# A mixture-of-experts stage in chunks: all up products, then all down products

### What is the reference?

```python
logits = jnp.einsum('bsd,de->bse', x, gate_w) + gate_b
probs = jax.nn.softmax(logits, axis=-1)
top_probs, top_idx = jax.lax.top_k(probs, 2)
top_probs = top_probs / jnp.sum(top_probs, axis=-1, keepdims=True)
dispatch = jnp.sum(jax.nn.one_hot(top_idx, n_experts, dtype=x.dtype) * top_probs[..., None], axis=-2)
h1 = jnp.einsum('bsd,edh->bseh', x, w1)
h2 = jnp.einsum('bsd,edh->bseh', x, w2)
hidden = jax.nn.silu(h1) * h2
expert_out = jnp.einsum('bseh,eho->bseo', hidden, w3)
return jnp.einsum('bseo,bse->bso', expert_out, dispatch)
```

### What was edited?

PE's loop becomes, for each chunk: `ups` and `other_ups` of all 16 experts, then all 16 `down`. For that all 32 gated states of a chunk are kept: 24 more `hidT` buffers lie in `big`, where attention's tiles were. `BANK1` rotates over four banks, bank 4 among them (the second expert of a chunk waits for the sum's add, since bank 4 held it); a chunk's last turns keep clear of bank 4. `BANK2` rotates over four banks in every chunk. The two late gates run on DVE in one piece after turn 31, and the exponential with its two table loads on ACT after turn 31. PE transposes quarter 6 after the first chunk's down products, and quarter 7 after the up products of expert 16. On SP `spread(1)` moves ahead of the last two `keep`.

```diff
         def dispatchT(r):
-            return bank[5 if r in LATE else 7][0:2 * NE, 128:128 + QC]
+            return bank[5 if r == LATE[0] else 7][0:2 * NE, 128:128 + QC]
-        hidT = [hidden[:, CW * i:CW * i + CW] for i in range(8)]
+        hidT = [hidden[:, CW * i:CW * i + CW] for i in range(8)]\
+            + [big[:, NE * CW + CW * i:NE * CW + CW * i + CW] for i in range(2 * NE - 8)]
-        BANK1 = [6, 4] + [(0, 1, 6)[i % 3] for i in range(TURNS - 2)]
-        BANK2 = [(2, 3, 7)[i % 3] if i < FF else (2, 3, 7, 5)[i % 4] for i in range(TURNS)]
+        BANK1 = [6, 4] + [(0, 1, 6, 4)[i % 4] for i in range(26)] + [6, 0, 1, 6]
+        BANK1 += ([(0, 1, 6, 4)[i % 4] for i in range(28)] + [0, 1, 6, 0]) * (len(CHUNKS) - 1)
+        BANK2 = [(2, 3, 7, 5)[i % 4] for i in range(TURNS)]
...
-            for r in range(NQ // 2, NQ):
+            for r in range(NQ // 2, LATE[0]):
                 keep(r)
-            for j in range(1, len(CHUNKS)):
+            spread(1)
+            for r in LATE:
+                keep(r)
+            for j in range(2, len(CHUNKS)):
                 spread(j)
...
                 after(pe, silu_a, max(turn_before(BANK1, i + b) + 1 for b in range(2)))
+                if expert % NE == 1:
+                    after(pe, add_v, expert // NE)
...
-                for expert in range(0, NE * len(CHUNKS), 2):
-                    if expert == NE:
-                        pe.wait_ge(dt_a, NQ)
-                    if expert:
-                        ups(expert)
-                        other_ups(expert)
-                    ups(expert + 1)
-                    other_ups(expert + 1)
-                    if expert:
-                        down(expert - 2)
-                        down(expert - 1)
-                    if expert + 1 in LATE_STEPS:
-                        dispatch_transposed(LATE_STEPS[expert + 1])
-                down(NE * len(CHUNKS) - 2)
-                down(NE * len(CHUNKS) - 1)
+                for j in range(len(CHUNKS)):
+                    for e in range(NE):
+                        expert = NE * j + e
+                        if expert:
+                            ups(expert)
+                            if expert == NE + 1:
+                                pe.wait_ge(dt_a, NQ)
+                            other_ups(expert)
+                        if expert == NE:
+                            dispatch_transposed(LATE[1])
+                    for e in range(NE):
+                        down(NE * j + e)
+                    if j == 0:
+                        dispatch_transposed(LATE[0])
...
-                        if i % 2 and i // 2 in LATE_STEPS:
-                            dispatch_transposed(LATE_STEPS[i // 2])
-                        if i == LAST_EXP:
+                        if i == FF - 1:
                             act.preload_act_table_set("natural_log_exp_and_others")
                             gate_exponentials(NQ - 1)
                             act.preload_act_table(ACT.Silu)
+                            dispatch_transposed(LATE[0])
+                        if i == FF + 1:
+                            dispatch_transposed(LATE[1])
...
-                    if i and i % 2 == 0 and late:
-                        late.pop(0)()
-                    after(v, down_p, i // 2 - 3)
-                    v.tensor_tensor(hidT[i % 8][:, 0:hi - lo], bank[BANK2[i]][:, 0:hi - lo], sT[i % 4][:, 0:hi - lo], ALU.mult)\
+                    after(v, down_p, i // 2 - NE + 1)
+                    v.tensor_tensor(hidT[i % FF][:, 0:hi - lo], bank[BANK2[i]][:, 0:hi - lo], sT[i % 4][:, 0:hi - lo], ALU.mult)\
                         .then_inc(hid_v, 1)
-                    if i >= FF and i % FF == 3:
-                        add(i // FF - 1)
-                add(len(CHUNKS) - 1)
+                    if i == FF - 1:
+                        for r in LATE:
+                            for part in gating(r):
+                                part()
+                    if i % FF == FF - 1:
+                        add(i // FF)
```

More of the change, by code:

```diff
@@ L308, in program @@
         LATE = [NQ - 2, NQ - 1]
-        LATE_STEPS = {5: NQ - 2, 9: NQ - 1}
-        LAST_EXP = 7
         TURNS = FF * len(CHUNKS)
-        BANK1 = [6, 4] + [(0, 1, 6)[i % 3] for i in range(TURNS - 2)]
-        BANK2 = [(2, 3, 7)[i % 3] if i < FF else (2, 3, 7, 5)[i % 4] for i in range(TURNS)]
+        BANK1 = [6, 4] + [(0, 1, 6, 4)[i % 4] for i in range(26)] + [6, 0, 1, 6]
+        BANK1 += ([(0, 1, 6, 4)[i % 4] for i in range(28)] + [0, 1, 6, 0]) * (len(CHUNKS) - 1)
+        BANK2 = [(2, 3, 7, 5)[i % 4] for i in range(TURNS)]
         def turn_before(banks, i):
@@ L965, in down @@
                         mm = pe.matmul(bank[4][64 * b:64 * b + 64, 0:hi - lo], w3[:, e, :],
-                                       hidT[(2 * expert + b) % 8][:, 0:hi - lo], start=(e == 0), stop=(e == NE - 1))
+                                       hidT[(2 * expert + b) % FF][:, 0:hi - lo], start=(e == 0), stop=(e == NE - 1))
                     mm.then_inc(down_p, 1)
-                for expert in range(0, NE * len(CHUNKS), 2):
-                    if expert == NE:
-                        pe.wait_ge(dt_a, NQ)
-                    if expert:
-                        ups(expert)
-                        other_ups(expert)
-                    ups(expert + 1)
-                    other_ups(expert + 1)
-                    if expert:
-                        down(expert - 2)
-                        down(expert - 1)
-                    if expert + 1 in LATE_STEPS:
-                        dispatch_transposed(LATE_STEPS[expert + 1])
-                down(NE * len(CHUNKS) - 2)
-                down(NE * len(CHUNKS) - 1)
+                for j in range(len(CHUNKS)):
[12 more added lines that the diff above has]
+                        dispatch_transposed(LATE[0])
             pe.wait_ge(params_in, PARAMS)
@@ L1757, in experts @@
             def experts():
-                late = [part for r in LATE for part in gating(r)]
                 def add(j):
```

### Where does the old version spend its time?

One profiled execution on the slowest core, in us unless ns is written; L12 is line 12 of the kernel. 1 busy time (PEld: TensorE's weight loads), 2 busy tenths in 40 slices (PEclk: granted clock), 3 DMA queues, 4 the chain that ended last, 5 costly groups with the idle time before them and its releaser, 6 DMA issues.

```text
span 774.3 us, 11938 instructions
## 1 busy us (share of the span) xinstructions
PE 695.7 (90%) x3858; PEld 329.0 (42%) x3858; DVE 533.5 (69%) x844; ACT 433.4 (56%) x795; POOL 441.6 (57%) x410
## 2 busy tenths in 40 slices
PE   5689999999999997857988888789999999999997
PEld 2344444544545453425566666423333333333332
DVE  3399899989989899584488886494444445444443
ACT  1688777868687875633655654653333333434342
POOL 1388777878787776854776666334344444444440
PEclk9999999999999999776999997999999999999999
DMA  4366564535545444313000000645944533543300
GB/s 132 123 156 156 130 160 127 124 84 132 123 127 125 120 113 100 75 39 78 2 2 4 4 5 5 139 83 105 186 85 107 107 78 83 107 107 84 82 1 20
DMA packets 30061, 70.06 MB, mean 90 GB/s; under 512 B 4564, under 2 KB 20136, under 8 KB 29608
## 3 DMA queue, kind: packets, MB, share of 16 engines
q1 hardware_dynamic: 29688, 68.58, 37.7%
q10 hardware_dynamic: 304, 0.63, 0.2%
HBM read 66.77 MB, written 2.43 MB: 89 GB/s over the span
## 4 chain that ended last, share of the span: by engine, by line
PE 44%; DVE 6%; ACT 3%; issue 1%; DMA 1%; POOL 0%; SPq 0%; DVEq 0%; POOLq 0%; ACTq 0%
PE pair L881 22%; PE pair L965 11%; PE pair L795 3%; ACT big L1254 2%; PE pair L844 2%; PE pair L810 2%; PE pair L858 1%; DMA big<-dispatched 1%; PE pair L762 1%; PE pair L820 1%; PE pair L867 1%; PE pair L873 1%; DVE big L1615 1%; DVE big L1616 1%; DVE big L1623 0%
## 5 line engine op out<-in xcount | busy, mean ns | idle before, releaser
L1772 DVE TENSOR_TENSOR hidden<-pair,tmp 128x502 f32<-128x502 f32 (+1 forms) x192 | 121.6, 675 | 126.9 <-PE pair L881 101.1
L1922 POOL TENSOR_TENSOR hidden<-xs,big 128x502 f32<-128x502 f32 (+1 forms) x96 | 111.8, 1165 | 165.9 <-PE pair L881 143.9
L1321 ACT ACTIVATE tmp<-pair 128x502 f32<-128x502 f32 (+1 forms) x192 | 102.5, 586 | 155.1 <-PE pair L881 155.1
L1948 POOL TENSOR_TENSOR big<-big 94x512 f32<-94x512 f32 (+3 forms) x120 | 89.0, 776 | 44.7 <-DVE big L1676 44.7
L881 PE MATMUL pair<-xs,w 64*128 64x502 f32 (+1 forms) x384 | 106.5, 631 | 0.0
L881 PE MATMUL pair<-hidden,w 64*128 64x502 f32 (+1 forms) x384 | 97.8, 585 | 5.5 <-DVE hidden L1772 3.3
L1466 DVE TENSOR_TENSOR_SCAN pair<-tmp,pair 128x750 f32<-128x750 f32 (+1 forms) x56 | 95.9, 1712 | 8.5 <-ACT tmp L1055 8.2
L1794 POOL TENSOR_TENSOR big<-big,work 128x750 f32<-128x750 f32 (+1 forms) x28 | 45.7, 1634 | 80.2 <-ACT big L1029 80.2
L965 PE MATMUL pair<-hidden,w 128*64 128x502 f32 (+1 forms) x384 | 91.1, 596 | 0.0
L523 PE MATMUL pair<-big,work 128*128 128x512 f32 x112 | 61.5, 631 | 3.7 <-DVE work L1478 3.6
L881 PEld LDWEIGHTS pair<-hidden,w 64*128 64x128 f32 x384 | 36.6, 187 | 51.9 <-issue 46.1
(11 more groups left out here) (199 smaller groups left out, 1221.4 us busy)
## 6 DMA issues: line engine op xcount, KB each, us to landing
big<-dispatched SPq DMA_DIRECT2D x40, 502.0 KB, 6.6
spread<-rowsd SPq DMA_DIRECT2D x48, 375.0 KB, 5.7
spread<-rowsd SPq DMA_DIRECT2D x48, 187.5 KB, 3.4
big<-in_x SPq DMA_DIRECT2D x12, 375.0 KB, 6.3
big<-dispatched SPq DMA_DIRECT2D x8, 498.0 KB, 5.8
spread<-rowsd SPq DMA_DIRECT2D x8, 374.0 KB, 5.4
w<-in_w SPq DMA_DIRECT2D x5, 512.0 KB, 7.1
big<-in_x SPq DMA_DIRECT2D x1, 1500.0 KB, 8.3
```

The costliest lines, as they stand in the source:

```text
L1321: act.activation(sT[i % 4][:, 0:w], bank[BANK1[i]][:, 0:w], ACT.Silu).then_inc(silu_a, 1)
L1772: v.tensor_tensor(hidT[i % 8][:, 0:hi - lo], bank[BANK2[i]][:, 0:hi - lo], sT[i % 4][:, 0:hi - lo], ALU.mult)\
L1922: pool.tensor_tensor(xw[e % 4][:, 0:hi - lo], xs[:, lo:hi], wx[:, e, 0:hi - lo], ALU.mult)\
L1948: ins = eng.tensor_tensor(dst.rearrange("p u (h f) -> p u h f", f=HF)[:, :, :, at:at + m], t[:, :, :, 0:m], t[:, :, :, k:D], ALU.mult)
```

### How long did it take before?

| | |
|---|---|
| median of three runs | 778.7 us (776.71 to 779.01) |
| span of the profiled execution, first to last instruction | 774.3 us |
| start of the first `w2` product | 498.03 us |
| end of the last down product | 769.23 us |
| PE busy over the span | 90% |
| TensorE clock granted, slices 26 to 40 of 40 | 9 tenths or more |

### What was expected?

PE bounds the kernel, losing 0.46 us per two-expert period to changes of kind and SiLU waits. 16.0 + 9.8 - 0.7 = 25.1 off 778.7 (span 774.3 plus 4.4) gives 753.6 us, range 750 to 766.

### Faster or slower?

The edit saved 3.0% of the run time.

The changed kernel takes **751.4 us** (median of four runs, 748.5 to 756.1), the kernel before in the same series 777.7: a ratio of 0.9695, 95% interval 0.9657 to 0.9733, or 26.3 us less. Two further series of the same pair gave 751.7 against 776.8 (ratio 0.9675, 0.9625 to 0.9724) and 750.8 against 775.2 (0.9698, 0.9667 to 0.9728). The forecast was 753.6.

The account below looks back on a forecast made before the run.

Parts of the forecast that it names:

- PE's pace of 0.84 in a long up row: PE's up groups in a row start 0.84 us apart, bounded by 0.84 and 0.94, with weights loaded ahead.
- Chunks 1 to 5, 16.0: Product order in the chunks after the first: 40.8 us each against 44.0, 3.2 gained in each, 16.0 together.
- The first chunk, 9.8: First chunk's down products and quarter 6 transposes end at 539.7 instead of 549.5, a gain of 9.8 us.
- Transposes of quarter 7, 0.7: They now fall into chunk 1: 0.43 plus 0.3 for two changes of kind and late loads, costing 0.7 us.
- The late gates under the down products: 28 DVE steps of 0.32, 9.0 us, hidden under the first chunk's 13.6 of down products with 3 us left.
- The transfers taken at zero: First chunk's dispatch weight transfers on SP's queue: a wait of 0.6 us is the bound, taken as zero.
- The distance from span to median, 4.4, taken as fixed: Median of three runs lies 4.4 us above the profiled span of 774.3; kept fixed, giving 778.7 before the saving.
- Late weights in the long up rows: Rival: every `w1` group in the up rows pays 0.1 us for weights not loaded ahead; 762.5, chance 0.12.
- the wider form: Of the late-weights rival: no up step's load is hidden, 38 us more, 792, slower than before; chance 0.03.
- A slow start or an overrun of the gates: Rival: first chunk keeps its slow start (759.2) or stretched gate steps run past the down products (762); 758 to 764, chance 0.08.
- No step's load hidden: Rival: each step of the up products pays for its weight load, 64 x 6 x 0.1 = 38 us; 792, chance 0.03.
- Gated states and POOL's products shutting each other out: Rival: DVE's gated states and POOL's products never overlap in an up part, 7.3 us more per chunk; 798, chance 0.03.

Follow-up runs that it names:

- the run again: The changed kernel run once more with nothing edited, beside the first three variants: 751.7 us.
- the experiment with three banks: Changed kernel with `BANK1`, for the `w1` groups, rotating over three banks as before: 758.9 us, +7.2 against the changed kernel.
- with three banks it is back: Changed kernel with `BANK2`, for the `w2` groups, on three banks in the first chunk only: 755.6 us, +4.8 against the changed kernel.
- the gates between the experts: Changed kernel with the late gates in pieces between the first six experts' gated states, table loads and exponential behind turn 7: 759.8 us, +8.1.
- Behind the add: Changed kernel with the late gates on DVE moved behind the first chunk's add, uncovered by down products: 760.4 us, +8.7.
- the kernel with four experts up and four down: Changed kernel with `BANK1` on three banks and each chunk in four parts, four experts' up products, then their down products: 771.4 us, +20.7.
- the order with `w2` on four banks: Changed kernel with `w1` on three banks and late gates between the first experts, keeping the product order and four `w2` banks: 766.6 us.
- both repeats: The changed kernel run unedited in two further series: 751.7 and 750.8 us.

### Why the prediction came near, and the step that missed

From expert 1's `w1` group to the last matmul the kernel before takes 269.4 us (499.86 to 769.23) and the changed kernel, in the run again, 244.7. That is 24.7 saved; the prediction's sum was 25.1.

- **PE's pace of 0.84 in a long up row:** right. The prediction argues it from a `w2` group whose load stood ahead, and says that no trace shows a `w1` group behind a `w2` group with its weights early. The trace of the kernel before has one, below, behind the `w2` group of 502.08 in the earlier trace rows: its load stands 0.42 ahead. The early load was there to be read, though not the pace, as the next `w2` group waits. The rows of the changed kernel show it through the row, and the experiment with three banks shows the other bound, 1.78 per expert.

```profile
502.58 0.23 PEld L881 LDWEIGHTS pair<-xs,w 64*128 64x128 f32 x2 [0.20 <-issue]
503.00 1.04 PE L881 MATMUL pair<-xs,w 64*128 64x502 f32 x4
```

- **Chunks 1 to 5, 16.0:** 40.86 each, predicted 40.8. Before, they take 769.23 - 549.5 = 219.7; now 204.65 (540.32 to 744.97). That is 15.1, with 0.6 for the moved transposes in it (chunk 1 is 41.48), so 15.7.
- **The first chunk, 9.8:** 40.01 instead of 49.6, so 9.6. The bank wait is gone by the `w2` table, as argued: with three banks it is back at 1.11, and the chunk is 5.5 longer. With the gates between the experts it is 5.3 longer. The two together exceed the 9.6, so they share a part and can't be added.
- **Transposes of quarter 7, 0.7:** 0.62 (41.48 - 40.86).
- **The late gates under the down products:** 8.8 us at 0.32 a step, predicted 9.0, with 3.5 left before the transposes, predicted 3. Steps were not stretched, POOL being quiet. Behind the add they cost 8.7, so the cover was worth what the prediction said it would.
- **The transfers taken at zero:** right for all behind POOL's first product, by its idle time in the page's groups.
- **The distance from span to median, 4.4, taken as fixed:** this step missed. In the changed kernel's four runs the time is 1.8 to 1.9 above the span, run by run (756.1 and 754.2 in the profiled one), and so it is in the runs of the kernel before in the later series (783.46 and 781.6, for one). By that the profiled execution of the kernel before took about 776.2, an estimate from its span of 774.3, and about 2.5 of the 4.4 was only that it lay under the median of three runs. The medians of the kernel before over more runs, 775.2 to 777.7, are all below 778.7. That alone would put the forecast 2.5 too high, and the saving of 25.1 for 24.7 takes 0.4 off; it was 2.2 too high. The forecast came near by the saving, not by luck, but its last 2 us rest on scatter.
- **A clock at 2.4 GHz at the experts' start:** put at no cost without a word, as the trace of before shows it high there. In the profiled execution of the changed kernel it was not so and cost 2.9. The runs of the changed kernel lie 7.6 apart, and such stretches may be a part of that; it was not tested run by run.

**The rivals.** Late weights in the long up rows (762.5): out, by the load at 601.25. The sentence behind the wider form, that weights load beside running matmuls only where the row group differs (the Trainium skill, TensorE: Matmul & The Clock Gate, The mechanism), disagrees with the trace: the load at 601.25 stands in the 64-row halves that the group of 600.83 is using, and the next group still starts 0.84 after it. The measurement decides. A slow start or an overrun of the gates (758 to 764): the bank wait of the start is gone, by a first chunk of 40.01; the overrun is real as a mechanism, as the kernel with four experts up and four down shows, but the changed kernel has 3.5 us to spare. No step's load hidden (792): out by the same load. Gated states and POOL's products shutting each other out (798): out, by the 1.27 at 601.92 beside the 1.25 at 602.04. The other half of that reading holds: a gate step that reads two operands in SBUF took 1.05 at 548.19 beside POOL's product in the four-and-four kernel, and 0.29 without it (the same line at 543.80 in that kernel). The Trainium skill, SBUF — State Buffer, SBUF: two separate sides, says that DVE and POOL share a pair of ports as an exclusive lock, which takes in DVE's operations with two inputs in SBUF beside a POOL operation that reads SBUF. The rows agree: the gate step is held up, and the gated state, with one input in PSUM, is not.

### What carries over to other kernels?

Where the bounding engine shows 90% busy before and after, compare the starts of its groups, not its share: the 0.1 between a load ahead and a load behind a wait was worth 7 us here, and one more bank in the rotation removed it. Work on a helper engine that no one waits for soon belongs under the longest stretch in which nobody waits for that engine, and the length of that stretch is to be compared with the work whenever the order changes: here 13.6 against 8.8 was enough, and a cover of under 4 was not. When a sum is made from one profiled execution, take the distance from that execution's own time, and count the rest of the way to the median as scatter.

### What did the runs show of the hardware beyond that?

The clock of TensorE at the experts' start differs from run to run. With 2.10, 2.14 and 2.23 us of idle time ahead of the first `w2` group (the changed kernel, the gates between the experts, the order with `w2` on four banks) PE ran at 1.2 GHz (a granted clock of 0.50) for 3 to 7 us soon after, in the second of these only from about 497.6 on, behind a `w2` group and the gate products that still ran at 2.4 GHz. With 0.90 to 1.01 there, or 0.75 one step later, it did not (the kernel before, both repeats and five of the variants).

```profile
495.88 1.11 PE L882 MATMUL pair<-hidden,w 64*128 64x502 f32 x4 [2.14 <-POOL hidden L1925]
...
497.73 2.05 PE L882 MATMUL pair<-xs,w 64*128 64x502 f32 x4
```

Idle time is not all of it: in the kernel with four experts up and four down, 2.22 behind a row of down products left the clock at 2.4 GHz (the `w1` group behind the transposes of 545.34 takes 1.11), and 2.77 soon after brought it down. What decides it is not shown, as no run changed the idle time alone. A wait of 2 us that costs 1.6 to 2.9 more behind it was no term of the prediction. An idle time ahead of a chain should be priced with that possibility, from the rows of the kernel at hand.
